# Larger pieces for most of an adjacency stream, smaller pieces for less of its end, and an epsilon kept as a 65th column

## The diff under test

The adjacency comes in other pieces: 2, 2, four of 4, twice 8, 8, 4, twelve of 4 (to step 111), six of 2 and eight of 1. So 32 steps come in pieces of 8. Chunk 0 runs ahead from the second round on and has its last step at 97 instead of 100; its copy, turn and Square move to steps 102, 107 and 111, and the features' parts are split in earlier steps. The Squares of chunks 1 to 3 get scales, and a 65th column holds epsilon, so that the sum over 65 columns is the variance with epsilon (four times that for chunks 2 and 3); an operation on GpSimd and one on VectorE go, and the Sqrt has no scale and bias.

```diff
@@ -15,8 +15,7 @@
             steps.append((left[c], c))
             left[c] -= 1
 
-    for n in range(4):
-        take(0, 1, 2, 3)
+    take(0, 1, 2, 3)
     other = 0
     while left[0] >= 0:
         take(0, 1 + other % 3, 1 + (other + 1) % 3)
@@ -32,7 +31,7 @@
 
 def _pieces(steps):
 
-    sizes = [2, 2] + [4] * ((steps - 4 - 48) // 4) + [2] * 16 + [1] * 12
+    sizes = [2, 2] + [4] * 4 + [8, 8, 4] * 2 + [4] * 12 + [2] * 6 + [1] * 8
     firsts = [4 + sum(sizes[:n]) for n in range(len(sizes))]
     assert firsts[-1] + 1 == steps
     return list(zip(firsts, sizes))
@@ -75,8 +74,8 @@
     LAG = 2
     H = C // 2
     WARM = 12
-    SINGLES = STEPS - 12
-    COPY0, TURN0, SQUARE0 = 106, 110, 113
+    SINGLES = STEPS - 8
+    COPY0, TURN0, SQUARE0 = 102, 107, 111
     sched = _schedule(NB)
     pieces = _pieces(STEPS)
     final = [max(s for s in range(STEPS) if sched[s][1] == c) for c in range(CH)]
@@ -85,7 +84,7 @@
         if b < NB - 1:
             before[s] = max(e for e in range(s) if sched[e][1] == c)
             after[before[s]] = s
-    assert final == [100, 129, 130, 131]
+    assert final == [97, 129, 130, 131]
     RES0, RES_STEP = 12, 8
     LSB = 128
     TAG = 2 ** 14
@@ -131,11 +130,10 @@
         scale = sb("scale", [P, 1], fp32)
         start_last = sb("start_last", [P, 1], fp32)
         start = sb("start", [P, 1], fp32)
-        sq = sb("sq", [P, TILES, D], fp32)
+        sq = sb("sq", [P, TILES, D + 1], fp32)
         ss = sb("ss", [P, TILES], fp32)
-        var = sb("var", [P, TILES], fp32)
+        var = sb("var", [P, TC], fp32)
         mhalf = sb("mhalf", [P, TC], fp32)
-        eps = sb("eps", [P, 1], fp32)
         root = sb("root", [P, 2 * TC], fp32)
         inverse = sb("inverse", [P, 2 * TC], fp32)
         other = sb("other", [P, 2 * TC], fp32)
@@ -236,11 +234,12 @@
                              base=0, pattern=[[-1, 2 * D]], channel_multiplier=1).then_inc(centre_done, 1)
             gp.memset(ident[:], 0.0).then_inc(ident_done, 1)
             gp.memset(mhalf[:], -0.5).then_inc(mhalf_done, 1)
-            gp.memset(eps[:], 4 * EPS).then_inc(mhalf_done, 1)
+            gp.memset(sq[:, TC:2 * TC, D], EPS).then_inc(mhalf_done, 1)
+            gp.memset(sq[:, 2 * TC:, D], 4 * EPS).then_inc(mhalf_done, 1)
             pool.wait_ge(ident_done, 1)
             gp.affine_select(out=ident[:], in_=ident[:], compare_op=ALU.not_equal, fill=1.0, base=0,
                              pattern=[[-1, P]], channel_multiplier=1).then_inc(ident_done, 1)
-            pool.wait_ge(mhalf_done, 2)
+            pool.wait_ge(mhalf_done, 1)
             pool.wait_ge(squared, 1)
             for n in range(6):
                 w = D >> n + 1
@@ -253,9 +252,7 @@
             gp.tensor_tensor(rstd[:, 0:TC], var[:, 0:TC], mhalf[:], ALU.pow).then_inc(powered, 1)
             tiles = slice(TC, 2 * TC)
             pool.wait_ge(summed, 1)
-            gp.tensor_scalar(var[:, tiles], ss[:, tiles], 1.0 / D, EPS, ALU.mult, ALU.add).then_inc(varied_pool, 1)
-            pool.wait_ge(varied_pool, 2)
-            gp.tensor_tensor(rstd[:, tiles], var[:, tiles], mhalf[:], ALU.pow).then_inc(powered, 1)
+            gp.tensor_tensor(rstd[:, tiles], ss[:, tiles], mhalf[:], ALU.pow).then_inc(powered, 1)
 
         @block.tensor
         def _(pe):
@@ -384,9 +381,11 @@
             support_copy(2, sums[:, 1], 4)
             support_copy(3, sums[:, 0], 5)
             def square(c):
+
+
                 act.wait_ge(turned, c + 1)
-                nc.scalar.activation(sq[:, c * TC:(c + 1) * TC, :].rearrange("p (n h) d -> p n h d", h=2), h_ps[c],
-                                     ACT.Square).then_inc(squared, 1)
+                nc.scalar.activation(sq[:, c * TC:(c + 1) * TC, 0:D].rearrange("p (n h) d -> p n h d", h=2), h_ps[c],
+                                     ACT.Square, scale=(1.0, 0.125, 0.25, 0.25)[c]).then_inc(squared, 1)
 
             for s in range(1, STEPS):
                 weigh(s)
@@ -398,8 +397,7 @@
             for c in range(1, CH):
                 square(c)
             act.wait_ge(summed, 3)
-            act.wait_ge(mhalf_done, 2)
-            nc.scalar.activation(root[:], ss[:, 2 * TC:], ACT.Sqrt, scale=4.0 / D, bias=eps[:, 0:1]).then_inc(rooted, 1)
+            nc.scalar.activation(root[:], ss[:, 2 * TC:], ACT.Sqrt).then_inc(rooted, 1)
             act.wait_ge(powered, 2)
             for n in range(TC // 2):
                 for h in range(2):
@@ -475,6 +473,8 @@
             def sum_squares(c):
                 tiles = slice(c * TC, (c + 1) * TC)
                 dve.wait_ge(squared, c + 1)
+                if c == 1:
+                    dve.wait_ge(mhalf_done, 3)
                 v.tensor_reduce(ss[:, tiles], sq[:, tiles, :], AX.X, ALU.add).then_inc(summed, 1)
 
             def norm(c):
@@ -492,14 +492,15 @@
                 carry(s)
                 carry(s + 1)
                 n = s // 2
-                if 4 <= n < 9:
-                    split_step(1, n - 4)
-                if 9 <= n < 14:
-                    split_step(2, n - 9)
-                if 14 <= n < 19:
-                    split_step(3, n - 14)
-                if 19 <= n < 24:
-                    split_step(4, n - 19)
+                if 4 <= n < 7:
+                    for m in range(2 * (n - 4), min(2 * (n - 4) + 2, 5)):
+                        split_step(1, m)
+                if 7 <= n < 12:
+                    split_step(2, n - 7)
+                if 12 <= n < 17:
+                    split_step(3, n - 12)
+                if 17 <= n < 22:
+                    split_step(4, n - 17)
                 if s == 24:
                     dve.wait_ge(bias_out, 1)
                 if s == COPY0:
@@ -516,16 +517,14 @@
                 sum_squares(c)
             tiles = slice(2 * TC, 4 * TC)
             dve.wait_ge(summed, 3)
-            v.tensor_scalar(var[:, tiles], ss[:, tiles], 4.0 / D, 4 * EPS, ALU.mult, ALU.add).then_inc(stepped, 1)
-            dve.wait_ge(stepped, 1)
-            v.reciprocal(inverse[:], var[:, tiles]).then_inc(stepped, 1)
+            v.reciprocal(inverse[:], ss[:, tiles]).then_inc(stepped, 1)
             dve.wait_ge(rooted, 1)
             v.reciprocal(half[:], root[:]).then_inc(stepped, 1)
-            dve.wait_ge(stepped, 2)
+            dve.wait_ge(stepped, 1)
             v.tensor_tensor(other[:], root[:], inverse[:], ALU.mult).then_inc(stepped, 1)
+            dve.wait_ge(stepped, 3)
+            v.tensor_tensor(rstd[:, tiles], other[:], half[:], ALU.add).then_inc(stepped, 1)
             dve.wait_ge(stepped, 4)
-            v.tensor_tensor(rstd[:, tiles], other[:], half[:], ALU.add).then_inc(stepped, 1)
-            dve.wait_ge(stepped, 5)
             norm(3)
             norm(2)
 
```

## The computation

```python
support = input @ weight                       # 4096 x 64
mask = (adj != 0).astype(support.dtype)
rank = jnp.cumsum(mask, axis=1)
deg = rank[:, -1:]
k = jnp.minimum(deg, 100.0)
pos = rank - (deg - k)
w = mask * jnp.where(pos > 0, 0.5 ** (k - pos), 0.0)
out = w @ support + bias
x = _layernorm(x + out, axis=-1)               # eps 1e-5
```

## Where the time went without the edit

| what | value |
| --- | --- |
| median of 3 runs | 182.46 us (182.3 to 182.55) |
| profiled execution, its own time | 182.67 us |
| profiled execution, span | 180.9 us |
| TensorE busy | 165.1 us (91%) |
| ScalarE busy | 152.4 us (84%) |
| VectorE busy | 147.6 us (82%) |
| DMA queue of the adjacency, share of 16 engines | 92.2% |
| HBM | 68.76 MB read, 386 GB/s over the span |

### One profiled run, no edit

The page is one execution under the profiler, slowest core; times in us unless marked ns, Lnnn a source line. Parts: engine busy times, 40 slices in busy tenths (PEclk is TensorE's granted clock), DMA queues, the critical chain, the costliest instruction groups (busy, mean ns, idle before and its releaser), DMA issues.

```text
span 180.9 us, 3792 instructions
## 1 busy us (share of the span) xinstructions
PE 165.1 (91%) x1400; PEld 83.4 (46%) x1400; DVE 147.6 (82%) x247; ACT 152.4 (84%) x155; POOL 14.9 (8%) x34
## 2 busy tenths in 40 slices
PE   7979969999999999999999999999989899999930
PEld 2765634534354455555444444455434354454420
DVE  4796979897999789988877777998868778998782
ACT  3279966969699699999989988899978779999953
POOL 6000000000000000000000000000000005980040
PEclk9999999999999999999999999999999999999996
DMA  5999999999999999999999999999999999996105
GB/s 181 421 440 427 435 424 427 433 417 435 424 422 431 424 427 424 435 415 427 435 417 438 420 431 404 422 422 420 417 420 417 426 416 411 405 409 252 62 0 174
DMA packets 8738, 70.04 MB, mean 387 GB/s; under 512 B 913, under 2 KB 1937, under 8 KB 3857
## 3 DMA queue, kind: packets, MB, share of 16 engines
q1 hardware_dynamic: 8448, 69.55, 92.2%
q10 hardware_dynamic: 272, 0.26, 0.4%
HBM read 68.76 MB, written 1.05 MB: 386 GB/s over the span
## 4 chain that ended last, share of the span: by engine, by line
DMA 46%; PE 39%; DVE 6%; issue 2%; ACT 2%; SPq 2%; POOLq 1%; POOL 0%; DVEq 0%
DMA adj_sb<-in_adj_dram 46%; PE sums L310 21%; PE bits L291 14%; DVE marks L431 4%; PE sums L274 4%; ACT y L407 1%; DVE marks L439 1%; POOLq L104 1%; SPq L201 1%; ACT weights L373 1%; DVE ss L478 0%; ACT sq L388 0%; PE sums L320 0%; DVE rest L452 0%; SPq L196 0%
## 5 line engine op out<-in xcount | busy, mean ns | idle before, releaser
L373 ACT ACTIVATE weights<-bits,start 128x1024 int16<-128x1024 f32 x128 | 138.6, 1111 | 15.9 <-PE bits L291 14.6
L310 PE MATMUL sums<-weights,parts 128*64 128x512 bf16 x792 | 107.5, 379 | 0.0
L431 DVE TENSOR_SCALAR marks<-adj_sb 128x2048 bf16<-128x2048 f32 (+1 forms) x70 | 78.6, 1123 | 12.0 <-issue 10.8
L291 PE MATMUL bits<-marks,rule 128*64 128x512 bf16 x528 | 79.7, 381 | 7.2 <-DVE marks L439 5.5
L310 PEld LDWEIGHTS sums<-weights,parts 128*64 128x64 bf16 x792 | 45.9, 110 | 39.5
L439 DVE TENSOR_SCALAR marks<-weights 1x1024 int16<-1x1024 int16 x128 | 49.9, 417 | 12.4 <-ACT weights L373 4.5
L291 PEld LDWEIGHTS bits<-marks,rule 128*64 128x64 bf16 x528 | 28.5, 110 | 43.9 <-DVE marks L439 16.1
L249 POOL TENSOR_TENSOR sq<-sq 128x256 f32<-128x256 f32 (+5 forms) x6 | 6.5, 1084 | 147.7 <-ACT sq L388 147.3
L274 PE MATMUL sums<-xT_sb,centre 128*64 128x512 f32 x16 | 7.5, 1029 | 0.0
L362 ACT ACTIVATE support<-sums,scale 128x512 f32<-128x512 f32 x4 | 2.7, 687 | 5.5 <-PE sums L268 5.5
L326 PE MATMUL bits<-warm 128*128 128x512 bf16 x12 | 5.3, 632 | 1.2 <-DVE warm L455 1.2
(11 more groups left out here) (53 smaller groups left out, 28.6 us busy)
## 6 DMA issues: line engine op xcount, KB each, us to landing
adj_sb<-in_adj_dram SPq DMA_DIRECT2D x20, 2048.0 KB, 20.1
adj_sb<-in_adj_dram SPq DMA_DIRECT2D x18, 1024.0 KB, 21.6
adj_sb<-in_adj_dram SPq DMA_DIRECT2D x12, 512.0 KB, 19.6
out_dram<-y SPq DMA_DIRECT2D x3, 256.0 KB, 2.2
xT_sb<-in_xwb_dram SPq DMA_DIRECT2D x1, 571.5 KB, 5.7
xT_sb<-in_xwb_dram SPq DMA_DIRECT2D x1, 526.0 KB, 3.9
last_sb<-in_adj_last_dram SPq DMA_DIRECT2D x1, 512.0 KB, 4.7
out_dram<-y ACTq DMA_DIRECT2D x1, 256.0 KB, 2.7
```

The costliest lines, as they stand in the source:

```text
L291: last = mm(bits[rows, s % 2, lo:lo + H], rule[:, rows], marks[s // 2 % MRING][:, m:m + H], start=True, stop=True)
L310: last = mm(sums[h * D:(h + 1) * D, c], parts[:, k, u, a], w[:, h * H:(h + 1) * H], start=(b == NB - 1 and a == 0), stop=(b == 0 and a == ...
L373: nc.scalar.activation(weights[s % WRING][:, 0:width], bits[:, s % 2, 0:width], ACT.Relu, bias=b0[:, 0:1]).then_inc(weighed, 1)
L431: v.tensor_scalar(marks[s // 2 % MRING][:, lo:lo + size * C], adj_sb[:, slot:slot + size].rearrange("p s e -> p (s e)"), 0.0, None, ALU.no ...
```

## Timing with the edit

The kernel needs nearly the same time, 0.32% less.

The changed kernel takes 181.86 us (median; 181.77 to 181.97) against 182.46 us before. The ratio is 0.9968, with a 95% interval of 0.9959 to 0.9977, so it is 0.60 us faster, about half of the gain that was forecast. The profiled execution took 181.85 us with a span of 180.1 us. The profiled execution of before took 182.67 us, 0.21 us over its median, so differences between the two traces (0.82 us in time, 0.8 us in span) are larger than those between the medians.

A forecast was written before the change was run, and what follows sets the result against it. The prediction took the kernel to be bound by the adjacency stream. It summed 182.46 - 0.96 (stream) - 0.28 (tail) = 181.2 us, range 180.4 to 182.3; faster 0.80, same 0.12, slower 0.08.

The forecast's parts named there:

- 0.96 us for twelve pieces fewer: Adjacency stream: 0.08 us overhead a piece; steps 88 to 111 save 0.48, 120 to 123 0.16, eights 0.32 us.
- the wait for pieces of eight: Step 24, marked at 38.97 us, would be marked about 4 us later; TensorE makes that up by about step 90.
- gain of 0.32 us forecast for the eights: Adjacency stream: 32 steps going from pieces of four to eight save 0.01 us each, 0.32 us.
- which leaves room for the gain: End of stream: TensorE idles 0.45 us before its last count, some 1.6 us over the last four counts.
- strongest danger: Eights and fours up to step 112 leave TensorE about 1.5 us of backlog, time 183.0 us; slower given 0.08.
- slack here: Moving chunk 0's copy, turn and Square takes some 0.5 us of ScalarE out of the backlog, counted as slack.
- 0.28 us for the tail: Tail: GpSimd's var, 0.20 us plus a 0.08 us gap to the pow, lies on the chain to ScalarE's last scaling.
- dropping VectorE's operation saves nothing: Tail: VectorE's var hides behind the Sqrt, so removing it saves nothing.

## Afterwards

### Why the prediction was half right

**Right: the adjacency stream got faster by about what was forecast.** The forecast took 0.08 us of overhead a piece and 0.96 us for twelve pieces fewer. In the profiled executions before and after the change the last mark moved from 168.20 us to 167.11 us, 1.09 us earlier. One such pair is not exact: with the old pieces and only the epsilon column changed the last mark stood at 167.77 us, and with the new pieces and an operation on GpSimd put back behind the stream at 166.90 us, so single pairs give 0.66 to 1.30 us, and the means of the two 0.98 us. Pieces of four kept their pace of 1.22 to 1.23 us a step before and after.

**Right: the wait for pieces of eight does no lasting harm.** VectorE waited 4.38 us for the first of them at step 24, and at step 84 it was 0.38 us ahead of the kernel before. The forecast had the wait made up by about step 90 at 0.15 us a step; by its own figures 4 us take 27 steps, to step 51. In the trace VectorE's marks wait for a landing once at step 52 and then again from step 84 on. The gain of 0.32 us forecast for the eights is not shown: with the eights replaced by fours the kernel took 182.25 us, 0.1% faster than before instead of 0.3%, with intervals that overlap, and in the trace the last mark came no later (167.09 us).

**Wrong: "which leaves room for the gain".** This is the main step that failed. The forecast added up waits of 0.29 to 0.45 us ahead of the last four counts, 1.6 us, as idle time of TensorE, and took the stream's whole gain to the last count. Those waits stand in the rows of the weight loads, which overlap the matmuls. The counts themselves, in the kernel before:

```profile
164.73 0.60 PE L291 MATMUL bits<-marks,rule 128*64 128x512 bf16 x4
...
165.81 0.60 PE L291 MATMUL bits<-marks,rule 128*64 128x512 bf16 x4
...
167.01 0.62 PE L291 MATMUL bits<-marks,rule 128*64 128x512 bf16 x4
...
168.23 0.62 PE L291 MATMUL bits<-marks,rule 128*64 128x512 bf16 x4
...
169.47 0.62 PE L291 MATMUL bits<-marks,rule 128*64 128x512 bf16 x4
```

They are 1.08, 1.20, 1.22 and 1.24 us apart. At TensorE's 1.08 us a step the room was 0.42 us, not 1.6 us: TensorE had a backlog up to step 128 before the change too, and caught up with the landings only at step 129. After the change it no longer catches up. With fours up to step 111, step 108 can't be marked before its whole piece has landed, at 141.96 us instead of 140.64 us. From its count at 143.76 us TensorE then worked without idle time, 25.09 of 25.10 us, up to the last count at 168.76 us. The count of step 127 comes at 164.44 us, 0.29 us earlier than before, and these 0.29 us with the 0.42 us of room are the 0.71 us by which the last count moved. The distance from the last mark to the last count grew from 1.27 us to 1.65 us, so 0.38 us of the stream's gain was lost to this backlog.

The forecast named the backlog as its strongest danger, with 1.5 us, and left it out of the sum. With fours up to step 119 the same mechanism cost 1.08 us at the last count and the kernel took 182.88 us, slower than before the change. That the landing of the last pieces doesn't set the end shows in the changed kernel with an operation on GpSimd put back behind the stream: its last mark came 0.21 us earlier, at 166.90 us, but its last count at 168.75 us, only 0.01 us earlier. A mark that the data allows earlier is of use only where the work left behind it, at 1.08 us a step, isn't longer than the stream that is left.

**Wrong: Chunk 0's moves as "slack here".** The forecast saw in the earlier copy, turn and Square some 0.5 us of ScalarE and gave it no part in the sum. What counts is the turn, which is work of TensorE. With the old order put back into the changed kernel the last count came 0.83 us later and the time rose to 182.64 us, above the kernel before (182.33 us beside it). The turn stood at step 110, inside the stretch without idle time, and put the counts around it 1.77 us apart instead of 1.08 us; at step 107 it fits into the wait for the piece of steps 108 to 111, with little to spare: the counts of steps 107 and 108 are 1.85 us apart there. The move is what lets the larger pieces show at the end.

**Wrong: 0.28 us for the tail.** The forecast followed the chain that the profile shows as the last, from GpSimd's pow to ScalarE's scaling and its store. That chain did get 0.28 us shorter. But the stores of the last three chunks share the DMA and run as one burst near 340 GB/s, which begins with the store of chunk 3, scaled by VectorE. From the start of that scaling to the end of the span it is 4.8 us before the change and after it; VectorE's own chain became only 0.11 us shorter (6.64 us to 6.53 us from the last count). The forecast held that dropping VectorE's operation saves nothing; on this chain the timelines show the gain, as the Sqrt takes 0.22 us instead of 0.31 us and both reciprocals start sooner. With the epsilon column alone the kernel took 182.27 us against 182.36 us, a difference that is not clear of the noise. With an operation on GpSimd put back into the changed kernel, ScalarE's store was issued 0.29 us later and the span stayed at 180.1 us. The Trainium skill says in "DMA: Bandwidth & Descriptors", section "Issuing engines are not separate DMA queues", that DMAs started by the scalar, sync and gpsimd engines run on the same 16 DMA engines and interleave. The trace agrees that the engines are shared: ScalarE's store and SyncE's two form one burst, with a DMA share near 1.0 for 2 us. Interleaving it shows for some 0.2 us only: ScalarE's store, issued at 176.81 us, moves its packets from 178.4 us on, when SyncE's two are nearly through (178.6 us). So an earlier issue of that store gains nothing.

**The main cause of the outcome:** the adjacency arrives about 1 us earlier because it comes in fewer pieces, but TensorE, at 1.08 us a step behind the last piece of four, follows only in part: in the profiled pair the last mark is 1.09 us earlier and the last count 0.71 us. The tail adds 0.11 us. In the two spans this is -1.09 + 0.38 - 0.11 = -0.82 us (180.9 to 180.1 us). By the medians 0.60 us remain, of which the epsilon column alone gave 0.09 us. The order of the steps is not what speeds up the stream: with the old order put back, the last piece landed at 167.02 us by the trace's semaphore events, as in the changed kernel (167.09 us). The forecast's -0.96 - 0.28 missed the backlog and took a tail that was hidden.

### What to carry to other kernels

For a stream consumed in steps, the last large piece begins a stretch of back-to-back work; its landing plus the steps left times the consumer's pace is one bound on the end, the last landing another, and both must be computed for every change of sizes. Work that can be moved, such as an early chunk's epilogue, belongs ahead of a landing that is waited for anyway. When several stores leave together, look at what starts the burst, not at the store that the profile's chain ends on.

### What was not expected of the hardware

The overhead of one more DMA in a full queue is small: 12 pieces fewer moved the last mark by 0.66 to 1.30 us, about 0.05 to 0.11 us a piece, while a piece takes some 20 us from issue to landing. The Trainium skill's page "DMA: Bandwidth & Descriptors", section "Anatomy of one DMA — SWDGE (gpsimd) path", gives a fixed cost of about 2.0 us a DMA on that path and puts most of it down to completion latency, not setup; an estimate from that figure, 24 us for twelve pieces, would hold only if each waited for the one before. These traces, of DMAs issued by SyncE, show the DMA share at 1.0 from 60 to 140 us, so what latency a piece has is hidden behind the data of the others; no DMA of that other path is in them.

A piece of two behind which only single steps follow can already begin the last stretch: with fours ending at step 103, step 122 was marked at 157.00 us, and from the count of step 123 on TensorE's counts stood 1.08 us apart to the end.
